# Making V of pairs 2 to 7 between the attention steps of a fused attention and MLP block

### Which function is being tuned?

```python
def _layernorm(x): return (x - mean(x)) / sqrt(var(x) + 1e-5)

# x: [8, 2048, 1024]; W_qkv: [16, 1024, 192]; W_out: [16, 64, 1024]
def attn(x, W_qkv, W_out):
    qkv = einsum('bsd,ndh->bnsh', x, W_qkv)
    q, k, v = split(qkv, 3, axis=-1)
    p = softmax(einsum('bnqh,bnkh->bnqk', q, k) / 8 + causal_mask, axis=-1)
    out = einsum('bnqk,bnkh->bnqh', p, v).reshape(B, -1, S)
    return einsum('bds,nhd->bsd', out, W_out)

def ffn(x, w1, b1, w2, b2):          # width 4096
    return relu(x @ w1 + b1) @ w2 + b2

x = x + attn(_layernorm(x), W_qkv, W_out)
x = x + ffn(_layernorm(x), w1, b1, w2, b2)
```

### What does the change do?

V of pairs 0 and 1 alone (256 columns) is made in the front; V of pairs 2 to 7 becomes `v` items in the attention loop: 384 of them instead of 64. Their weights are loaded pair by pair into `wvp_sb`, four buffers used in turn. The step strings are written anew, the Q/K weights get other slots and loading times, and the score of step n+2 is issued behind the items of step n instead of ahead of them. The column sums of W_out come ahead of the last two V chunks.

```diff
-WQKSTEP, W2STEP = 2, 250
+PV0 = 2
+NV0 = 2 if PV0 > 2 else 1
+VCOLS = 128 * PV0
+VDC = DC // NV0
+WQKSLOT = {1: 4, 2: 6, 3: 2, 4: 0, 5: 4, 6: 6, 7: 2}
+WQKSTEP = {4: (0, 4, 4), 5: (4, 60, 4), 6: (8, 96, 4), 7: (12, 132, 4)}
...
 ORDERS = [o.split() for o in (
...
-        - ff fffa bf ffppp ppp fffff fa bf fpp pppp pppfpp pppff ff fffa bfff fppf pppfff p pppp
-        pppfp ffpppp pffppp fff fff afbff ffpp pppp ppppf pfpf fpfpf pfpfp fffpf pfp ppff
-        fpppppppp
+        pfffff pf ffp fffpffffpf ppppp pppvv vvvvv vvva bvvvvvv ppp ppfpfff ffff faffbf
+        fffppfpppp ppppp pvppvvvvvvv vvvvvvvv ab ffff ffff ffffffffpp pppp ppppvvv vvvvvp
+        ppvpvvv vvvpvpppp ppp ffffff ffa bff ffffpp pffppp pppp pppvpvvvpvvv v ppvvvp
...
-        wv7_sb = asb("wv7_sb", [128, DC, 128], BF16)
+        wvp_sb = asb("wvp_sb", [128, 4, DC, 128], BF16)
...
+            wqk_load(1)
             for k in range(4):
                 e.dma_start(
                     wout_sb[:, 2 * k:2 * k + 2, :],
...
+            wvp_load(PV0)
+            wqk_load(2)
+            for p in range(PV0 + 1, PV0 + 4):
+                wvp_load(p)
             for i in range(8):
                 w2_cast(i)
+            e.wait_ge(pe_v, TC)
+            wqk_load(3)
+            cast = 8
+            for p in range(4, NPAIR):
+                used, first, apart = WQKSTEP[p]
+                if p >= PV0 + 4:
+                    e.wait_ge(pe_vl, 4 * (p - 4 - PV0) + 4)
+                    wvp_load(p)
+                if used:
+                    e.wait_ge(pe_f, used)
+                for dc in range(DC):
+                    e.wait_ge(pe_s, first + apart * dc)
+                    e.dma_start(
+                        AP(wstage, WQKSLOT[p] * 1024 + dc * 256, [[8 * 1024, 128], [1, 256]]),
+                        AP(wqk_d, p * 128 * DC * 256 + dc * 256, [[DC * 256, 128], [1, 256]]),
+                    ).then_inc(wqk_in[p], 16)
+                    if dc % 2 == 1:
+                        w2_cast(cast)
+                        cast += 1
...
-            def v_half(u):
+            def v_first(c):
+                e.wait_ge(act_lnf, c + 1)
                 for dc in range(DC):
...
-                        bankap(2 + u % 4, cols),
+                        bankap(2 + c % 4, VCOLS),
                         lnf_sb[:, dc, c * 128:(c + 1) * 128],
-                        AP(wstage, 4 * h * 1024 + dc * cols, [[8 * 1024, 128], [1, cols]]),
+                        AP(wstage, dc * VCOLS, [[8 * 1024, 128], [1, VCOLS]]),
...
-            def v_last(m):
+            def v_fill(m):
                 i, q = divmod(m, 16)
+                pair, g = PV0 + i // 4, i % 4
...
-                            wv7_sb[r:r + 64, dc, :],
+                            wvp_sb[r:r + 64, pair % 4, dc, :],
...
-            for n in range(NSTEP + 1):
-                if n + 2 < NSTEP:
-                    score(n + 2)
+            for n in range(NSTEP):
                 for what, i in ITEMS[n]:
...
+                if n + 2 < NSTEP:
+                    score(n + 2)
```

More of the change, by code:

```diff
@@ L39 @@
 NP, NPSB = 12, 8
-WQKSTEP, W2STEP = 2, 250
[L44 to L50, removed]
+PV0 = 2
[3 more added lines that the diff above has]
+WQKSLOT = {1: 4, 2: 6, 3: 2, 4: 0, 5: 4, 6: 6, 7: 2}
+W1SLOT = (0, 1, 4, 5, 6, 7, 2, 3)
+WQKSTEP = {4: (0, 4, 4), 5: (4, 60, 4), 6: (8, 96, 4), 7: (12, 132, 4)}
+W2STEP = 250
+W1FIRST = ((0, 16, 168), (1, 16, 172), (2, 20, 204), (3, 20, 208), (4, 24, 240), (5, 24, 244),
+           (6, 28, 284), (7, 28, 286))
+NVG = 4 * (NPAIR - PV0)
+STATS0 = {6 * NST + 25: (0, 0), 6 * NST + 26: (1, 0), 6 * NST + 27: (2, 0), 6 * NST + 28: (3, 0),
+          7 * NST + 19: (0, 1), 7 * NST + 20: (1, 1), 7 * NST + 21: (2, 1), 7 * NST + 22: (3, 1)}
 WARM = (1, 2, 2, 3)
@@ new lines @@
+        fbfffff pp pppp ppppfpppp ppp pfpfpppf ffff f ffafbf fffpp pppp ppppff pf fffffp ff
+        fffff fpp pppp
+    """,
+    """
+        ppppvv vvvvvv pvv vvvvvvpppp ppp ffff ffff faffbf fff fpppppp - vvvvvvvv vvvvab vvvv
+        ppppp pfppppp ppfpfff fff ffafbfffff pp pppp pppvv vpvvpvvv pvpvvvv vpvvppppp pppff
+        ffffff afff fbf fffpp pppp ppppvvv vvvvv vppvvvv vvvpp ppp
+    """,
+    """
+        pfffff pf ffp fffpffffpf ppppp pppvv vvvvv vvva bvvvvvv ppp ppfpfff ffff faffbf
+        fffppfpppp ppppp pvppvvvvvvv vvvvvvvv ab ffff ffff ffffffffpp pppp ppppvvv vvvvvp
+        ppvpvvv vvvpvpppp ppp ffffff ffa bff ffffpp pffppp pppp pppvpvvvpvvv v ppvvvp
@@ new lines @@
+    """,
+    """
+        pvvpvpvpv ppppp ppfpfffffff ffafbfffff pppp ppv vvvv vvvvvavb vvv vvpp pppp pppppf
+        ppfpf fffff ffa fbff fffpp pppp ppppv vvvvpvv pvp vvvvvvvpv ppppp pppff fff fff afbf
+        ffff ffpp pppp ppppv pvvppvpvvvv pvpvvp vpvvvvp ppp ppff
+    """,
+    """
+        fpfppff - ppff pffffffff a b vvvvvvvv vvvvv vvvppp ppp ffffffff fafbffff ffpp pppp
+        pppppvvvpvpp vvvv vvvvvvvv ab fffffp pff f ffpffffffppp pppp pppvv vvvvvv vvpvvvvvvp
+        pppp pppff fff fffa bffff pp ppfppfpp fpp fpppp pppp
@@ new lines @@
+    """,
+    """
+        ppppvp pvppp pppvvvv vv vvvvvvvv ab ffffppp pppfff f ff ffafbf ff pppppp ppvvvvvvvv
+        vvvvvvvvppp pp pffffff ff afffb fff ffpp pppp ppppvvvv vpvvv pvvvvpvvvvp pp
+        pppffpfpp ffff f fffafb fff ppfpppp pppp pppvvp vpvvpv vpvp
+    """,
+    """
+        pvpvv pvvvvvp ppp ppffpfppfffff ffffa bffff pp pppp vvvvvvvv vvvvvvvv ab fff fffpff
+        fpffffffpfppp ppppp ppvpvvvvvvv vvvvvvvv - abfffffff fp pfpf ffffffppp pppp pppvv
+        vvvvvv vvvpvvvvvp pppp ppffp fffff f ffafb fffffpp pppp ppppvvvvv vppp pv
@@ L97 @@
+    """,
+    """
+        vppvvvp pvvpvvvppp - pppppfppfpfffff f fffafbffff pp pppp vvvvvvvv - vvavvbvvv vpp
+        ppppfppppp fppf pffff f fffafb ffff ppppp pp vvppp vppv vppppv pp pppp - va vb pvpv
+        pvpp pppp vvpp ppvpvvp p ppppppppppppppab -
     """,
 )]
-REST = ""
 assert all(len(o) == NST for o in ORDERS)
@@ L123, in in_order @@
     rows = []
-    for n in range(NSTEP + 1):
+    for n in range(NSTEP):
         row = []
-        for what in ORDERS[n // NST][n % NST].strip("-") if n < NSTEP else REST:
+        for what in ORDERS[n // NST][n % NST].strip("-"):
             row.append((what, num[what]))
@@ L129, in in_order @@
         rows.append(row)
-    assert num == {"p": 2 * NSTEP, "f": 64 * (NPAIR - 1), "a": 4 * NPAIR, "b": 4 * NPAIR, "v": 64}
+    assert num == {"p": 2 * NSTEP, "f": 64 * (NPAIR - 1), "a": 4 * NPAIR, "b": 4 * NPAIR,
+                   "v": 64 * (NPAIR - PV0)}
     return rows
@@ L201, in build_program @@
         with nc.sbuf_tensor("k0_sb", [128, S], BF16):
-            with nc.sbuf_tensor("wf_sb", [128, 3, 2048], F32) as wf_sb:
+            with nc.sbuf_tensor("wf_sb", [128, 2048 + DC * VCOLS], F32) as wf_sb:
                 pass
@@ L247, in build_program @@
         wout_in = [sem(f"wout_in{i}") for i in range(4)]
[L248 to L251, removed]
+        wv0_in = [sem(f"wv0_in{i}") for i in range(NV0)]
+        wvp_in = [sem(f"wvp_in{p}") for p in range(NPAIR)]
+        wqk_in = [sem(f"wqk_in{p}") for p in range(NPAIR)]
         w2_scr = sem("w2_scr")
@@ L289, in sync @@
                     e.dma_start(
-                        wf_sb[:, 0, :], AP(wqk_d, 0, [[DC * 256, 128], [1, DC * 256]])
-                    ).then_inc(wqk0_in, 16)
-                    for i in range(2):
+                        wf_sb[:, 0:2048], AP(wqk_d, 0, [[DC * 256, 128], [1, DC * 256]])
+                    ).then_inc(wqk_in[0], 16)
+                    for i in range(NV0):
                         e.dma_start(
-                            wf_sb[:, 1 + i, :], AP(wv_d, 2048 * i, [[DC * 512, 128], [1, 2048]])
+                            wf_sb[:, 2048 + i * VDC * VCOLS:2048 + (i + 1) * VDC * VCOLS],
+                            AP(wv_d, i * 128 * VDC * VCOLS, [[VDC * VCOLS, 128], [1, VDC * VCOLS]]),
                         ).then_inc(wv0_in[i], 16)
@@ L301, in sync @@
             e.wait_ge(w2_scr, 16 * 24)
-            e.wait_ge(pe_vl, 4)
+            e.wait_ge(pe_vl, NVG)
             e.wait_ge(pe_pv, NSTEP)
@@ L349, in w2_rows, with wqk_load, wvp_load @@
                 ).then_inc(w2b_in[ww // 8], 16)
+            def wqk_load(p):
+                e.dma_start(
+                    slotap(WQKSLOT[p], [[1, DC * 256]]),
+                    AP(wqk_d, p * 128 * DC * 256, [[DC * 256, 128], [1, DC * 256]]),
+                ).then_inc(wqk_in[p], 16)
+            def wvp_load(p):
+                e.dma_start(
+                    wvp_sb[:, p % 4, :, :],
+                    AP(wvp_d, (p - PV0) * 128 * DC * 128, [[DC * 128, 128], [1, DC * 128]]),
+                ).then_inc(wvp_in[p], 16)
             e.dma_start(identb[:, :], identf_d.ap()).then_inc(cst_in, 16)
@@ L399, in gpsimd @@
                 w1_load(n)
-            e.wait_ge(pe_vl, 2)
+            e.wait_ge(pe_vl, NVG - 2)
             e.wait_ge(pe_f, 26)
@@ L433, in gpsimd @@
                 e.wait_ge(wout_in[i], 16)
[L434 to L437, removed]
```

(132 more changed lines are left out.)

48 lines of the change are left out of this document (12 added, 36 removed).

### What did one profiled run look like?

The page is one execution under the profiler, slowest core; times in us unless marked ns, Lnnn a source line. Parts: engine busy times, 40 slices in busy tenths (PEclk is TensorE's granted clock), DMA queues, the critical chain, the costliest instruction groups (busy, mean ns, idle before and its releaser), DMA issues.

```text
span 826.1 us, 21165 instructions; the slowest of 8 cores (821.9 to 826.1 us)
## 1 busy us (share of the span) xinstructions
PE 794.8 (96%) x9335; PEld 407.0 (49%) x9335; DVE 331.9 (40%) x590; ACT 319.7 (39%) x387; POOL 156.3 (19%) x240
## 2 busy tenths in 40 slices
PE   4999999999999999989999999999999999999998
PEld 2445455555555566554444444544444444444443
DVE  5660255365454555656541127321165311244111
ACT  2764499899999999951000000100001000000000
POOL 1040012221110001216234003250022330122000
PEclk9999999999999999989999999999999999999999
DMA  8999354444322101569992129961179911397011
GB/s 251 316 143 114 50 61 61 47 55 60 48 42 32 28 14 25 80 129 275 168 155 61 39 59 152 139 110 39 39 115 151 145 48 39 64 153 115 26 39 38
DMA packets 42026, 76.95 MB, mean 93 GB/s; under 512 B 5840, under 2 KB 11984, under 8 KB 41040
## 3 DMA queue, kind: packets, MB, share of 16 engines
q0 software_dynamic: 32816, 49.37, 42.5%
q1 hardware_dynamic: 9120, 26.23, 9.7%
HBM read 116.03 MB, written 14.68 MB: 158 GB/s over the span
## 4 chain that ended last, share of the span: by engine, by line
PE 88%; ACT 4%; DVE 4%; issue 2%; DMA 1%; DVEq 0%; SPq 0%; ACTq 0%
PE arena L708 27%; PE arena L733 27%; PE arena L514 10%; PE arena L602 7%; PE arena L574 7%; PE arena L470 5%; ACT p_sb L814 2%; PE arena L491 2%; PE arenab L442 2%; DMA x_sb<-x 1%; DVE obf_sb L886 1%; PE arena L623 1%; ACT lntm_sb L814 1%; PE arena L449 1%; ACT lnf_sb L755 1%
## 5 line engine op out<-in xcount | busy, mean ns | idle before, releaser
L708 PE MATMUL arena<-lnf_sb,wstage 128*128 128x512 bf16 x1024 | 223.8, 379 | 1.1 <-DVE h_sb L971 0.8
L814 ACT ACTIVATE p_sb<-arena 128x1024 bf16<-128x1024 f32 x192 | 177.6, 1027 | 3.7 <-PE arena L574 2.7
L708 PEld LDWEIGHTS arena<-lnf_sb,wstage 128*128 128x128 bf16 x1024 | 99.5, 98 | 119.6 <-issue 2.0
L514 PE MATMUL arena<-lnf_sb,wstage 64*128 64x512 bf16 x896 | 137.9, 376 | 0.1
L971 DVE TENSOR_SCALAR h_sb<-arena,b1c_sb 128x512 bf16<-128x512 f32 x128 | 95.5, 746 | 103.5 <-PE arena L708 102.7
L331 POOL DMA_DIRECT2D wstage<-w x128 | 67.8, 530 | 351.0 <-PE arena L708 276.6
L733 PE MATMUL arena<-w2hi_sb,h_sb 128*128 128x512 bf16 x512 | 115.7, 379 | 0.0
L733 PE MATMUL arena<-lnf_sb,h_sb 128*128 128x512 bf16 x512 | 115.7, 379 | 0.0
L574 PE MATMUL arena<-qpair,kpair 64*128 64x512 bf16 (+3 forms) x640 | 106.8, 346 | 6.0 <-issue 2.2
L985 DVE TENSOR_TENSOR x_sb<-arena,x_sb 128x512 f32<-128x512 f32 x32 | 22.1, 691 | 198.7 <-PE arena L733 198.7
L814 ACT ACTIVATE lntm_sb<-arena 128x1024 bf16<-128x1024 f32 (+1 forms) x96 | 84.0, 938 | 3.9 <-PE arena L574 3.5
(11 more groups left out here) (57 smaller groups left out, 509.8 us busy)
## 6 DMA issues: line engine op xcount, KB each, us to landing
wstage<-w POOLq DMA_DIRECT2D x128, 256.0 KB, 6.0
x_sb<-x SPq DMA_DIRECT2D x16, 512.0 KB, 20.9
y<-x_sb SPq DMA_DIRECT2D x32, 256.0 KB, 2.0
w2b<-w POOLq DMA_DIRECT2D x24, 256.0 KB, 5.4
w2hi_sb<-w2b SPq DMA_DIRECT2D x4, 1024.0 KB, 17.6
wstage<-wqk POOLq DMA_DIRECT2D x40, 64.0 KB, 3.4
wf_sb<-wv SPq DMA_DIRECT2D x2, 1024.0 KB, 16.8
wout_sb<-wout POOLq DMA_DIRECT2D x4, 512.0 KB, 12.9
```

The lines of the kernel that those rows point to most:

```text
L514: mm = e.matmul(bankap(6 + isk), AP(wstage, r * 8192 + ((pair - 1) % 4) * 2048 + dc * 256 + isk * 128, [[8 * 1024, 64], [1, 128]]), lnf_sb ...
L708: mm = e.matmul(bankap(ww % 4, TF), wstage[:, n % 8, dc * 128:dc * 128 + 128], lnf2_sb[:, g % 2, dc, :], start=(dc == 0), stop=(dc == DC - ...
L814: at(e.activation(p_ap(n, 0, [[512, 2], [1, w]]), AP(arena, 2 * (n % 2) * 512, [[AR, 128], [512, 2], [1, w]]), AF.Exp, scale=0.125), pe_s, ...
```

### How long did it take before?

| | us |
|---|---|
| time, median of 3 | 830.4 (828.78 to 831.05) |
| span of the profiled execution, slowest core | 826.1 |
| spans of the 8 cores | 821.9 to 826.1 |
| busy: TensorE / VectorE / ScalarE / GpSimd | 794.8 / 331.9 / 319.7 / 156.3 |
| chain that ended last | PE 88%, ACT 4%, DVE 4% |
| granted TensorE clock, mean of each core | 0.992 to 0.996 |

### Did it help?

The edit cost 2.2% of the run time.

The changed kernel takes 848.5 us (median), the kernel before 830.2 us in the same series: the ratio is 1.0218, interval 1.0196 to 1.0241. It is slower by 2.2%; the forecast was 811 us. In some executions one die's cores, or all of them, ran at a lower granted clock and took longer (953.2 us in one of the four here): the ratios leave these out, the medians do not.

The account below looks back on a forecast made before the run. TensorE was taken to bound the front, and ScalarE attention until the added work makes TensorE its limit. Front -33 us and attention +14 us, with the MLP unchanged, take 830.4 us to 811 us, range 804 to 822.

Parts of the forecast that it names:

- 30 us free there: Attention: TensorE's work before the change takes 235 us of a stage of about 265, leaving some 30 us free.
- What limits the front: Front: TensorE sets the pace, so removing 34.6 us of V products shortens the path, counted as 33 us.
- The prices and counts of TensorE's items: Attention: TensorE's items at row prices take 235 us; 320 `v` items at 0.112 us add 36, making 271.
- The step that failed: Attention: lockstep of two nearly full engines and V groups sharing banks cost waits, taking 271 to 278 to 279 us.
- One limit for the whole stage: Attention: TensorE with 271 us becomes the limit of the stage, ScalarE close behind with about 258 to 262.
- The rival named in the prediction: Attention: bunched V items starve ScalarE, nearly all 36 us appear, front gives 30; about 835 us; chance of slower 0.05.

### Why was the prediction wrong?

The prediction: the front loses 33 us of V products, attention gains 36 us of TensorE work but only 14 us of time, since TensorE had 30 us free there; 811 us. Measured: 848.5 us, slower by 2.2%. By the means of the 8 cores the front gave 28.2 us and the loop took 46.4 us more, together +18.2, which is the measured difference. The main cause: TensorE, now the limit of the loop, waited for its own instructions, 23.5 us on the slowest core's chain (17.8 us a core by the mean), nearly two thirds of it because of bulk transfers that the loop now runs under; the sum allowed 7 us for all waits.

- **What limits the front: right, its size a little off.** The first exp starts at 68.9 instead of 97.1 us. Of the missing 5 us, 2.5 are seen on the slowest core: 32 of the narrower V products took 0.16 and 0.21 us instead of 0.108. The granted clock there was 0.84 from 32 to 40 us and 0.80 from 40 to 48, where it had been 1.00 before; TensorE had been busy for 5.45 of the 8 us ahead of 32, and for 6.14 of the 8 us from 40. The price of the 384-column products was low by a little too: the row read gives 17.33 / 104 = 0.167 us, not 0.162.
- **The prices and counts of TensorE's items: right.** `f` 0.22 us a pair, scores 0.22, `v` 0.11 an item, PV 0.015 a product, as before. 271 us of work was forecast for the loop. With the W2 casts taken out of it, the chain has 260.9 us of items in the loop's middle, and those in its two ends come to 14 us at the same prices: 275 us. That TensorE would become the limit was right too.
- **The step that failed: 7 us for all waits of the loop (271 to 278).** The loop of the slowest core took 313.5 us. By its chain:

| loop of the slowest core, us | forecast | measured | measured without casts |
|---|---|---|---|
| TensorE's items | 271 | 279 | 275 |
| waits for instructions ("issue") | none | 23.5 | 8.2 |
| waits for ScalarE and VectorE in the middle | 7 in all | 6.6 | 6.6 |
| what the two ends take beyond their items | none | 5 | 5 |
| loop | 278 | 313.5 | 294.9 |

- **Waits for instructions had no term in the sum.** TensorE's instructions come in blocks of 256 by DMA, and the next fetch starts only after a block has been entered. Where PV and `v` items are dense a block is used up in 3 to 4 us (from 90.67 to 93.7 us, for one). With the casts taken out its successor came in time or at most 1.6 us late; with the DMA engines fully busy its fetch started only 6.5 to 8 us after the block was entered. The change moved the loop's start from 97 us, when the bulk loads (weights and casts of W2) were over, to 69, while they last until about 98, and put 19% more products (7936 instead of 6656 in the loop) on an engine that no longer has slack. The stalls at block boundaries grew from 2.6 to 17.8 us a core and went with 0.94 us of loop for each us. Taking the casts away shortened this loop by 14.7 us and the old one by 1.8, and shrank the distance of the two kernels from 18 to 3.9 us. Only moving the first eight casts removed the stalls at the loop's start (8.0 to 1.0 us) and gave others back later: loop 5.3 us shorter. In the kernel before, the same eight casts put at the loop's start cost 11 us.
- **One limit for the whole stage.** The sum took the larger of TensorE's 271 and ScalarE's 262 us. But with the casts out the loop's last 12.6 us are short exps in a row, with no `f` and next to no `v` left to run beside them, and its first 6.2 us are exps too. TensorE's items in these ends (19.3 us with the steps around them) are worth 14 us, an estimate by the prices above, so the ends add 5 us to its work.
- **Even without the casts there was no gain.** The loop then is 33.5 us longer (means of 8 cores: 294.7 against 261.2), where 14 was forecast and the front gives back 28. A line through loop length and stalls of the 8 cores gives 292.7 us without any stalls, against 260.4 for the kernel before (263.0 less its 2.6): +32.
- **The rival named in the prediction** (V bunched between scores starves ScalarE, so that the demands of both engines add; attention +36, front -30, about 835 us) came near in its terms for the loop without casts (+33.5 and -28), and not in its mechanism: the middle of that loop is 261 of 275.6 us TensorE's own items in a row, and ScalarE is on its chain for 2.2 us. Scores issued ahead of the items again, the one variant of order that was tried, made the loop 4.5 us longer. That other step strings could shorten the ends or the waits is open; none was tried.

What stays open: the share of the stalls left without casts (6.5 us a core) that comes from density alone. Making each `v` item of two full-row products instead of four half-row ones removed most stalls (17.8 to 7.1 us), but mixing the two kinds made a score pair take 0.32 us instead of 0.22, and the kernel took 855.6 us. The 6.6 us of steps of ScalarE and VectorE in the middle were not split further.

### What carries over to other kernels?

Before moving work into a stage where another engine sets the pace, split the stage: the free time of an engine counts only where the moved work can run, and what it idles in the ends is added to its work (5 us here). When the move uses up the slack, give each kind of wait its own term: with the slack gone, waits for instructions cost 23.5 us of the loop where 7 us was allowed for everything. Count instructions as well as columns; where many small products run, look for "issue" waits with about 256 instructions between them, and keep bulk DMA out of such a stretch. When a stage is moved earlier, ask which transfers it now runs under.

### What was unexpected in the hardware?

- Under the bulk loads at the loop's start the fetch of TensorE's next 16 KB instruction block started 6.5 to 8 us after the block before was entered (mostly 0.1 to 2.5 us otherwise), though its packet took 1 us either way.
- The long stalls have an aftermath. TensorE stood still from 93.7 to 101.1 us on the slowest core. Its granted clock fell within that stall, at 96 us, to 0.50, the lower of its two levels (1.2 GHz), and stayed there until 106 us, 5 us after the work went on. In the chain a score pair took 0.43 us instead of 0.22:

```profile
93.71 7.37 issue
101.08 0.26 PE arena L624 x3
101.34 0.43 PE arena L594 x2
```

- Full-row products put between half-row ones went with slower neighbours: a score pair took 0.32 us instead of 0.22.
- Eight casts of 0.5 MB each, issued at the start of a loop of small products (97 us), cost 11 us of it against the same casts issued at 47 us. Without any of its 24 casts that kernel's loop is only 1.8 us shorter.
